# Order of store, load and value shuffles on the sync engine in a windowed attention kernel

## What was changed

The six shuffles of a step are issued in three pairs, in the order in which the heads leave PSUM; the store stands behind the first pair and the load behind the second. The first two pairs wait only for the first subtraction, which covers their four heads. Sources, destinations and sizes of all transfers stay.

```diff
-            def spread_values(n):
+            def spread_values(n, heads):
                 k = n % 3
-                sp.wait_ge(v_fv, 2 * n + 2)
+                sp.wait_ge(v_fv, 2 * n + (1 if heads[0] in VALUE_SLOTS[:4] else 2))
                 if n >= 3:
                     sp.wait_ge(p_av, n - 2)
-                for slot, h in enumerate(KEY_SLOTS):
+                for h in heads:
+                    slot = KEY_SLOTS.index(h)
                     sp.dma_start(vw[k][NK * slot:NK * slot + NK],
                                  folded_v[n % 2][:, VALUE_SLOTS.index(h)]).then_inc(s_vw[k], 16)
...
             for j in range(STEPS + 3):
                 if inside(j):
-                    spread_values(j)
+                    spread_values(j, VALUE_SLOTS[0:2])
                 if inside(j - 3):
                     store(j - 3)
+                if inside(j):
+                    spread_values(j, VALUE_SLOTS[2:4])
                 if inside(j + AHEAD):
                     load(j + AHEAD)
+                if inside(j):
+                    spread_values(j, VALUE_SLOTS[4:6])
```

## The computation

```python
x = jnp.roll(x, (-SHIFT, -SHIFT), axis=(1, 2))          # x here is the group-normalized input
xw = x.reshape(b, nh, WS, nw, WS, c).transpose(0, 1, 3, 2, 4, 5)
xd = xw.reshape(b, nh, nw, DP, DR, DP, DR, c).max(axis=(4, 6))
q = (xq @ Wq + bq) ; k = (xd @ Wk + bk) ; v = (xd @ Wv + bv)
attn = einsum('hbwpc,hbwqc->hbwpq', q * scale, k) + bias[:, None, None]
attn = jnp.where(mask, -jnp.inf, attn)
probs = jax.nn.softmax(attn, axis=-1)
out = einsum('hbwpq,hbwqc->hbwpc', probs, v) @ Wo + bo
return x_input + roll_back(out)                         # 4 x 256 x 256 x 192, float32
```

## The kernel as it stood

| | |
|---|---|
| time, median of 3 runs | 642.59 us (639.5 to 644.0) |
| profiled execution: its time, and the span of its slowest core | 638.51 us, 636.6 us |
| busy, share of the span | PE 65%, DVE 77%, ACT 45%, POOL 52% |
| DMA, sync engine's queue | 80640 packets, 138.45 MB, 78.7% of 16 engines' span |
| one step, between the evictions of folded values at 473.32 and 479.98 us | 6.66 us |

### One profiled run, no edit

One profiled execution on the slowest core, in us unless ns is written; L12 is line 12 of the kernel. 1 busy time (PEld: TensorE's weight loads), 2 busy tenths in 40 slices (PEclk: granted clock), 3 DMA queues, 4 the chain that ended last, 5 costly groups with the idle time before them and its releaser, 6 DMA issues.

```text
span 636.6 us, 24502 instructions; the slowest of 8 cores (626.3 to 636.6 us)
## 1 busy us (share of the span) xinstructions
PE 413.9 (65%) x10156; PEld 345.4 (54%) x10156; DVE 491.3 (77%) x861; ACT 285.8 (45%) x578; POOL 327.9 (52%) x618
## 2 busy tenths in 40 slices
PE   0000000000458998988888999889999988979984
PEld 0000000000246887777776887777787777867864
DVE  2789978778736977878886888796897877968763
ACT  0000000000037675666655766665776656756641
POOL 6000000000287777668575677785876866868510
PEclk9999999999969998999998999998999999999986
DMA  8999999999106899779687799986887887878654
GB/s 263 338 344 345 332 335 347 343 345 334 51 1 151 193 220 221 179 200 212 181 212 183 191 214 221 197 226 180 199 230 206 210 212 200 214 203 193 161 139 137
DMA packets 81874, 141.02 MB, mean 222 GB/s; under 512 B 9570, under 2 KB 58980, under 8 KB 75620
## 3 DMA queue, kind: packets, MB, share of 16 engines
q1 hardware_dynamic: 80640, 138.45, 78.7%
q10 hardware_dynamic: 1124, 1.01, 0.7%
HBM read 76.50 MB, written 25.17 MB: 160 GB/s over the span
## 4 chain that ended last, share of the span: by engine, by line
PE 62%; DMA 18%; DVE 9%; issue 7%; POOL 1%; ACT 1%; SPq 1%; DVEq 0%; POOLq 0%; ACTq 0%
PE ps L592 58%; DMA stat_x<-stat_source 18%; DVE stats L417 5%; PE ps L695 5%; DVE part L421 1%; SPq L231 1%; ACT folded_k L550 0%; DVE x_buf L492 0%; DVE folded_v L450 0%; POOL z_b L300 0%; DVE pl L486 0%; POOL pooled_b L300 0%; POOL z_a L300 0%; ACT kv L543 0%; POOL pooled_a L300 0%
## 5 line engine op out<-in xcount | busy, mean ns | idle before, releaser
L550 ACT ACTIVATE folded_k<-ps 128x1024 f32<-128x1024 f32 (+1 forms) x128 | 96.8, 808 | 119.4 <-PE ps L592 119.4
L417 DVE BATCH_NORM_STATS2 stats<-stat_x 128x6 f32<-128x512 f32 x192 | 117.4, 676 | 34.0 <-DMA stat_x<-stat_source 33.4
L536 ACT ACTIVATE kh_a<-pooled_a 128x128 f16<-128x128 f32 x64 | 19.8, 310 | 190.6 <-POOL pooled_b L300 188.8
L592 PE MATMUL ps<-ph,vw 96*128 96x64 f16 (+1 forms) x2048 | 93.1, 199 | 2.7 <-DVE pl L486 1.7
L592 PEld LDWEIGHTS ps<-ph,vw 96*128 96x128 f16 (+1 forms) x2048 | 77.8, 107 | 26.4 <-issue 24.2
L450 DVE TENSOR_TENSOR folded_v<-ps,folded_v 128x768 f16<-128x768 f32 (+1 forms) x128 | 87.2, 723 | 5.7 <-ACT folded_v L558 5.7
L443 DVE SCALAR_TENSOR_TENSOR kv<-ps,kv 128x384 f16<-128x384 f32 x64 | 35.7, 558 | 68.9 <-ACT kv L543 68.9
L592 PE MATMUL ps<-pl,vw 96*128 96x64 f16 (+1 forms) x1024 | 86.9, 197 | 2.9 <-issue 2.9
L558 ACT ACTIVATE folded_v<-ps 128x768 f16<-128x768 f32 (+1 forms) x128 | 76.3, 648 | 14.3 <-PE ps L592 9.2
L344 POOL TENSOR_TENSOR rstd<-spread,power 128x2 f32<-128x2 f32 x1 | 0.7, 720 | 155.8 <-DVE spread L433 155.8
L592 PE MATMUL ps<-part,same_group 128*128 128x1 f32 x2 | 0.6, 362 | 122.0 <-DVE part L421 122.0
(11 more groups left out here) (103 smaller groups left out, 1070.7 us busy)
## 6 DMA issues: line engine op xcount, KB each, us to landing
stat_x<-stat_source SPq DMA_DIRECT2D x48, 1024.0 KB, 22.0
vw<-folded_v SPq DMA_DIRECT2D x384, 96.0 KB, 3.8
x_buf<-x SPq DMA_DIRECT2D x64, 384.0 KB, 6.2
y<-x_buf SPq DMA_DIRECT2D x64, 384.0 KB, 4.3
wkv<-Wkv ACTq DMA_DIRECT2D x1, 384.0 KB, 12.8
wq<-Wqt ACTq DMA_DIRECT2D x1, 256.0 KB, 16.7
wo<-Wo ACTq DMA_DIRECT2D x1, 192.0 KB, 7.3
out_bias<-out_bias_hl ACTq DMA_DIRECT2D x8, 0.4 KB, 6.3
```

What stands on the lines that cost most here:

```text
L417: last = nc.vector.bn_stats(stats[:, i * (CHUNK // BN) + b, :], stat_x[k][:, BN * b:BN * b + BN])
L536: nc.scalar.activation(kh_a[k][:], pooled_a[k][:], ACT.Copy)
L550: last = nc.scalar.activation(to, given, ACT.Copy)
L592: return nc.tensor.matmul(o, left, right, start=start, stop=stop, skip_group_check=True)
```

## Measured

Change in run time: +1.6%.

| | before | after |
|---|---|---|
| time, median | 643.25 us (639.5 to 644.0) | 653.44 us (649.36 to 654.95) |
| ratio to before, 95% interval | | 1.016, 1.0099 to 1.0222 |
| spans of the 8 cores in the profiled execution | 626.3 to 636.6 us | 637.3 to 651.8 us |
| mean granted clock of the cores | 0.959 to 0.977 | 0.947 to 0.969 |

The account below looks back on a forecast made before the run. The prediction took a compute loop, mostly PE, to bound the kernel. Store, load and shuffles gave 0 us per step and late code some us in either direction, for 641 us, range 634 to 650.

Parts of the forecast that it names:

- A compute loop sets the time: Work after the statistics: the chain that ended last lies 62% on PE, 9% on DVE, 1% on the sync queue.
- The store goes out 3 us earlier and that costs nothing: Sync queue, each step: store hardly waits behind two shuffles, goes out 3.1 us earlier; 0 us per step.
- The last shuffle, behind store and load: Sync queue: starts 0.6 us later, lands at 483.4 to 485.8, before the eviction due near 486.6; 0 us per step.
- Slower, if it is, by that wait: Shuffles landing after 486.6 hold eviction, subtraction and PE 0.25 us in each of 64 steps: about 657 us; chance 0.17.
- Of the "issue" on the chain, some is code that comes behind a busy DMA queue: "Issue" is 7% of the chain, about 45 us; a smoother queue changes its code part by some us either way.

## Afterwards

### Why the prediction was wrong

The main cause of the 1.6% (643.25 to 653.44 us): the load of the input now stands between the shuffles of folded values on the sync engine's queue instead of behind them. TensorE's instructions reach it in blocks, as 16 KB DMA packets, and it stops at the end of a block whose successor has not landed. With the load in its new place the packets asked for in the 3 us behind the subtraction of the maxima start later (1.83 us after TensorE has entered the block ahead, 1.56 before), the stops there grow from 5.9 to 11.7 us a core, all stops at block ends from 28.9 to 32.7 us (from 30.2 to 35.4 in the pair of kernels with a third buffer of folded values, in which no other wait takes part), and TensorE runs longer at the low clock behind them (31 to 44 us a core). With the load put back behind all six shuffles and the store left early the kernel took 644.75 us, ratio 0.9966; with the load alone moved, and enough buffers that nothing else waits (eleven of the input, three of folded values; no run had eleven with the order of before), it had a ratio of 1.0212. That the load's place costs the time is shown by these runs; that it does so through the stops and the clock is read from the traces, where a linear fit over the steps gives them 0.21 of the 0.23 us by which a step grew.

Point by point:

- *A compute loop sets the time, and the sync engine matters only if something lands late enough to stop a compute engine.* Right in form. Undisturbed steps take 6.05 us in both kernels. But only the shuffle, the store and the load were looked at. The fourth traffic that can land late, TensorE's own code, was 81 packets on its own queue on the page of the profile before, and it is what landed late.
- *The store goes out 3 us earlier and that costs nothing.* Right: with the shuffles in pairs and only the store between them the ratio was 0.9966 (0.9925 to 1.0007).
- *The last shuffle, behind store and load, lands 0.8 to 3.2 us before the eviction that needs it, so no engine waits.* Wrong. It used one step and median landings. The slowest 5% of the shuffles take 5.8 us or more for 4.8, and ScalarE waited 9.4 to 21.2 us a core for them.
- *Slower, if it is, by that wait.* The wait was real and was not the main cause. The 657 us forecast for this case come near the measured time, but for another reason. With a third buffer of folded values it was gone, and the changed order still had 1.0135, where the same buffer with the order of before had 0.9946. A wait that appears with a loss and has its size need not be its cause: without it, TensorE stopped at its code instead.
- *Of the "issue" on the chain, some is code that comes behind a busy DMA queue, and a smoother queue moves it by some us in either direction.* This is the step that failed: the time was put at 0 us per step from store, load and shuffles, and late code at some us of either sign. The mechanism was named, and then priced as noise about zero, with a sign that was left open. It cost 0.10 us of stops and 0.26 us of low clock more in each step, by the fit 0.21 us, some 13 us over 64 steps of the profiled executions. Its sum was there to be read: 28.9 us of stops in the kernel before, each priced at 1.1, and some 17 us of low clock in the steady steps at 0.4. It is also sensitive to the traffic: with loads of an eighth of their bytes the stops fell from 30.2 to 14.4 us and the kernel from 645.4 to 620.9 us (ratio to before, each on its chip, from 0.9946 to 0.9604). A term like that, under a change that does nothing but reorder the traffic, should have carried the range; 650 as its upper end, and 0.17 for slower, were too low.

The Trainium skill, "Runtime: NRT & Kernel Launch", section "Instruction fetch mechanics", says that the sequencer fetches its next 16 KiB block (256 instructions) by its own DMA queue while it runs the current one, and that the crossing costs a tail bump that is "mostly hidden". The traces agree on the block: 16 KB packets, with stops 125.2 matmuls apart, each matmul having a weight load beside it. They disagree on hidden: 28.9 us of 643 is 4.5% of this kernel.

Not settled: why the load's place delays the packets. The load's bytes alone are not it, since the surplus stayed 10 us (631.05 to 620.94) with an eighth of them; they have a part in it, since at the blocks asked for behind the subtraction of the maxima the surplus of stops fell from 6.7 to 2.7 us. What remains is the load's issue at the time when these packets are asked for (0.9 us behind the subtraction of the maxima for 2.6 before), or the pair of shuffles that now runs behind it. No run here separates these. In the kernels with loads of an eighth of their bytes most of the surplus of stops (14.4 to 21.3 us) lies at other blocks, and with the store alone early they stopped for 18.9 us without a clear loss of time, so that their surplus of time is only in part explained.

### What to carry to other kernels

In a long unrolled kernel look for idle stretches of TensorE that stand in the middle of waitless matmuls and come at a fixed distance in instructions: where a packet of the instruction queue lands just before each of them ends, they are code arriving late, and a reorder of DMA issues can move them (here the load's place did, the store's did not). Give a reorder a range by that sum, with the low clock behind it, and not only by the waits of the transfers that it reorders. When a new wait appears beside a loss, take it away by a buffer before it is called the cause, and compare with the same buffer in the kernel before.

### What the runs showed of the hardware

- TensorE stops at the end of a code block until about 1.5 us after the next 16 KB packet has landed; the packet itself takes 1.3 us under traffic and starts on average 2.2 us after TensorE has entered the block ahead of it. The engine needs 5.0 us for a block on average before and 5.1 after, 4.3 or less for the fastest tenth, so that the margin is often nothing: 2.2, 1.3 and 1.5 us make 5.0.
- The sync engine's issues of DMAs have a link to the code packets. An issue takes 0.59 us (median); some 55 a core take over 1 us, and 97% of those before and 94% after end 1.3 to 2.3 us after the start of a code packet, for 13% and 11% of the shorter issues. Together the long ones take about 84 us a core, 50 more than as many of the median length. What is shared was not tried.
- Cutting 336 KB from each step's 1,344 KB of transfers, together with a third buffer of folded values, took 4% off the kernel (ratio 0.9604; the buffer alone 0.9946) whose compute steps, where nothing disturbed them, stayed at 6.05 us.
